# Attention b of a fused layer stack: VectorE's side pieces of a step placed ahead of that step's maxima

### What does this kernel compute?

```python
x = x + attn_a(_layernorm(x), ...)   # per-head softmax of k^T v, then q times it
x = x + ffn(_layernorm(x), ...)      # 8 experts, top 2 of a router, gelu, layer norm
x = x + attn_b(_layernorm(x), ...)
x = x + ffn(_layernorm(x), ...)      # same weights

def attn_b(x, Wq, Wk, Wv, Wo):       # 16 heads of 8, T = 512, causal
    q, k, v = x @ Wq.T, x @ Wk.T, x @ Wv.T
    logits = where(causal_mask, neg, einsum('bhqd,bhkd->bhqk', q, k) * Dh ** -0.5)
    attn = softmax(logits)           # the maximum of each row is subtracted
    return einsum('bhqk,bhkd->bhqd', attn, v) @ Wo.T
```

### Which lines change?

VectorE's instructions of a step are reordered; their number and operands stay. `maxima(s)` and, every fourth step, `spread_maxima` come after the step's pieces instead of ahead of them. `max_into_q` and `x3_sum` stay first in the step. The programs of the other engines are as before.

```diff
--- before.py
+++ after.py
@@ -1314,10 +1314,6 @@
                     max_into_q(n)
                 if r == 12 and 0 <= b - 1 < B:
                     x3_sum(b - 1)
-                if 0 <= s < NHEADS:
-                    maxima(s)
-                    if s % 4 == 3:
-                        spread_maxima(s // 4)
                 if 0 <= b + 1 < B:
                     if r in (2, 3):
                         combine(b + 1, r - 2)
@@ -1348,6 +1344,10 @@
                         router_2(B + b - 2)
                     if r == 4:
                         slots(B + b - 2, TURN)
+                if 0 <= s < NHEADS:
+                    maxima(s)
+                    if s % 4 == 3:
+                        spread_maxima(s // 4)
                 if s == NHEADS + 5:
                     early_tiles(TURN)
                 if s == NHEADS + 8:
```

### Where does the old version spend its time?

One profiled execution on the slowest core, in us unless ns is written; L12 is line 12 of the kernel. 1 busy time (PEld: TensorE's weight loads), 2 busy tenths in 40 slices (PEclk: granted clock), 3 DMA queues, 4 the chain that ended last, 5 costly groups with the idle time before them and its releaser, 6 DMA issues.

```text
span 1002.9 us, 19265 instructions
## 1 busy us (share of the span) xinstructions
PE 800.0 (80%) x5477; PEld 623.3 (62%) x5477; DVE 661.3 (66%) x3039; ACT 425.4 (42%) x910; POOL 414.9 (41%) x420
## 2 busy tenths in 40 slices
PE   2666740999999699899989899898998678999900
PEld 2444530999999456665656566565665567999800
DVE  3677661484564778888788979797875363444466
ACT  1332310444344155555555555555555333344313
POOL 7547675385564201004040321314032276555556
PEclk9868755899999599999999999999999898999955
DMA  2311115577775522212323231312210565777453
GB/s 66 106 39 44 38 44 174 183 227 238 245 233 195 168 85 84 75 54 95 96 80 99 61 122 43 122 47 88 65 44 14 178 207 173 234 239 232 144 163 99
DMA packets 80776, 123.96 MB, mean 124 GB/s; under 512 B 12384, under 2 KB 51296, under 8 KB 80672
## 3 DMA queue, kind: packets, MB, share of 16 engines
q1 hardware_dynamic: 60352, 57.66, 18.7%
q10 hardware_dynamic: 11232, 46.17, 14.7%
q0 software_dynamic: 9088, 18.89, 5.4%
HBM read 84.83 MB, written 37.85 MB: 122 GB/s over the span
## 4 chain that ended last, share of the span: by engine, by line
PE 64%; DVE 18%; issue 8%; POOL 3%; DMA 3%; ACT 2%; SPq 1%; ACTq 0%; DVEq 0%; POOLq 0%
PE bank L1474 14%; PE bank L1483 13%; PE bank L1570 7%; PE bank L1543 7%; PE bank L1555 6%; DVE masked L1223 4%; PE bank L1379 3%; PE bank L1387 3%; PE bank L1559 2%; PE bank L1465 2%; POOL xg L380 2%; DVE l_st L870 2%; PE bank L1420 1%; ACT arena L701 1%; DVE z_st L870 1%
## 5 line engine op out<-in xcount | busy, mean ns | idle before, releaser
L1223 DVE CUSTOM_DVE_ANT_0 masked<-bank,mask 128x512 bf16<-128x512 f32 (+3 forms) x512 | 223.0, 487 | 63.8 <-PE bank L1543 62.7
L701 ACT ACTIVATE arena<-bank 128x512 f32<-128x512 f32 (+1 forms) x392 | 200.5, 528 | 137.0 <-PE bank L1559 122.5
L701 ACT ACTIVATE scratch<-bank,arena 128x256 f32<-128x256 f32 x312 | 123.5, 474 | 171.3 <-PE bank L1474 164.6
L1543 PE MATMUL bank<-k_alone,q_stack 128*128 128x512 f32 (+3 forms) x512 | 175.5, 388 | 9.9 <-DMA k_alone<-k_rows 5.1
L1555 PE MATMUL bank<-q_stack,k_alone 128*128 128x512 f32 (+3 forms) x512 | 157.8, 350 | 4.6 <-ACT arena L701 2.5
L380 POOL DMA_INDIRECT xg<-H,slot x128 | 124.4, 972 | 89.4 <-DVE slot L982 54.3
L1483 PEld LDWEIGHTS bank<-arena,scratch 128*128 128x128 f32 x1248 | 151.6, 192 | 4.1
L1474 PE MATMUL bank<-arena 128*128 128x256 f32 x624 | 153.5, 390 | 0.0
L1483 PE MATMUL bank<-arena,scratch 128*128 128x128 f32 x1248 | 151.8, 275 | 0.0
L389 POOL DMA_INDIRECT yg<-arena,dest x104 | 100.4, 966 | 92.0 <-DVE row_share L1100 71.3
L1474 PEld LDWEIGHTS bank<-arena 128*128 128x128 f32 x624 | 116.4, 197 | 13.7 <-issue 0.2
(11 more groups left out here) (213 smaller groups left out, 1098.6 us busy)
## 6 DMA issues: line engine op xcount, KB each, us to landing
arena<-in_experts ACTq DMA_DIRECT2D x78, 578.0 KB, 3.9
arena<-xg SPq DMA_DIRECT2D x78, 132.0 KB, 3.1
q_stack<-q_rows SPq DMA_DIRECT2D x32, 256.0 KB, 2.6
k_alone<-k_rows SPq DMA_DIRECT2D x128, 64.0 KB, 2.5
yl<-yg SPq DMA_DIRECT2D x24, 256.0 KB, 3.6
k_rows<-parts SPq DMA_DIRECT2D x24, 256.0 KB, 2.4
q_rows<-parts SPq DMA_DIRECT2D x24, 256.0 KB, 2.2
xg<-pad_rows SPq DMA_DIRECT2D x16, 132.0 KB, 2.8
```

The source lines that it names most:

```text
L701: return nc.scalar.activation(out_, in_, fn, **kw).then_inc(S[name], 1)
L1223: nc.vector.tensor_tensor_reduce(out=masked[:, done[0] % 2, 0:m], in0=src[:, c:c + m], in1=mask[:, L - m:L], scale=1.0, scalar=NEG, op0=AL ...
L1543: ins = nc.tensor.matmul(ASK[u][:, c0:c0 + (qt + 1) * P], q_stack[:, n % RK, qt * P:(qt + 1) * P], k_alone[:, n % RK, h % 4, 0:(qt + 1) * ...
```

### How long did it take before?

| what | value |
|---|---|
| median time | 1007.96 us |
| profiled execution, its own time | 1004.67 us |
| its span | 1002.9 us |
| PE busy | 800.0 us (80%) |
| DVE busy | 661.3 us (66%) |
| ACT busy | 425.4 us (42%) |
| attention b, 440 to 795 us: PE busy, DVE busy | 317.24 us, 277.84 us |

### What was expected?

The prediction took VectorE's work between values blocks as the bound. Its terms, -0.8 + 0.5 + 1.2 = +0.9 us a batch over about 5 full batches, gave +4 us: 1011.5 us, range 1003 to 1017.

### Faster or slower?

Change in run time: +1.7%.

The changed kernel takes 1025.98 us (median of 3 runs, 1024.64 to 1027.23) against 1007.96 us: ratio 1.0174, 95% interval 1.015 to 1.0197. That is 18.0 us slower, outside the predicted range. The ratios in this document are taken over the runs in the fast state and differ by up to 0.0013 from those of the medians. The traced executions lie further apart than the medians, 1004.67 us and 1027.23 us: 22.6 us.

A forecast was written before the change was run, and what follows sets the result against it.

The forecast's parts named there:

- VectorE's pieces between values blocks set the time: Attention stage: VectorE's work between one values block and the next sets the time; its idle wait there was 42.1 us.
- Gain in steps 7 to 10: Step 7's l2 statistics go into slack, step 8's norm and the turn behind come earlier: about 0.8 us a batch gained.
- Loss of about 0.5 us by step 5: Step 3's sum (0.69 us) enters slack, but step 5's z norm (about 1.1 us) and the normalizing leave it.
- Loss of about 1.2 us by steps 12 to 14: VectorE idles about 1 us for q's low part; the l3 norm (1.11 us) precedes step 13's maxima: 1.2 us a batch.
- Sum of 0.9 us a batch: Whole batch: -0.8 + 0.5 + 1.2 = +0.9 us, counted for about 5 full batches of eight: +4 us.
- The other side, 1001 us: Earlier turns and filled idle gaps count fully, later maxima stay hidden: 1 us a batch faster; faster by over 0.2%: 0.25.

### Why was the prediction wrong?

The main cause of the measured 18.0 us is TensorE's clock. The new order gives TensorE more and other pauses (20 of 1 us and more in the attention stage, 12 before), and around them the granted clock falls from 1.00 to 0.50 for a while: in 11 places of the stage after the change, in 2 before. With the pauses filled by matmuls that do nothing, and VectorE's program untouched, the half clock was gone from that stage and the kernel took 1011.53 us, 14.4 us less than the 1025.98 us of the change.

The smaller part is the order itself, and it too is larger than forecast. Between the traced executions the stage grew by 21.2 us, of which about 13 us are half clock and about 8 us are order; this is an estimate from the distances between blocks of values with and without half clock. If the order costs the same 8 us in the medians, the clock has the other 10 of the 18.0 us.

- *VectorE's pieces between values blocks set the time, and each piece is charged to the block that its step belongs to* (a values block is TensorE's product of four heads' exponentials with v, at the ends of steps 2, 6, 10 and 14): this fits the full batches. At full clock (pauses filled) one of them took 55.93 us against 55.09 us before, 0.84 us more, where 0.9 us was forecast, and three shares of it came out near the forecast ones, as follows; the fourth, 0.16 us from step 14 to step 2, was not forecast.
- *Gain in steps 7 to 10, about 0.8 us a batch*: measured 0.96 us from step 6 to 10 (12.37 instead of 13.33 us).
- *Loss of about 0.5 us by step 5, whose z norm leaves the slack*: measured 0.40 us of order from step 2 to 6. But it also opens pauses of 0.66 and 1.71 us ahead of the logits of steps 5 and 6, and in four batches the clock fell behind the longer one. With the pieces of steps 5, 12 and 13 put back behind their maxima and the rest left ahead, the kernel took 1001.95 us, the fastest of all.
- *Loss of about 1.2 us by steps 12 to 14, from VectorE's idling for the low part of q in step 12 and from the l3 norm in step 13*: measured 1.24 us at full clock, but nearly all of it by the second. Moving the low part of q alone made the kernel faster (1004.36 us against 1008.19 us): VectorE idled 0.94 us for it, but the turn that waits for it came earlier and the maxima of step 13 still nearly in time (TensorE waited 0.19 us for them). Moving the normalizing and the l3 norm of step 13 alone cost 10.1 us (1018.25 us) and 1.16 us of order a batch: they stand ahead of the maxima that free the next logits.
- *Sum of 0.9 us a batch, about 5 full batches, so +4 us, 1011.5 us*: this is the step that failed, in both of its factors. It took every matmul at the duration that it had before: the longer waits were foreseen, but not that matmuls behind them would run at 1.2 GHz. The projection of v took 2.02 instead of 1.11 us and a values block 3.01 instead of 2.36 us; such places cost 15.6 us after and 2.6 us before. The kernel before had shown the warning: behind its 2.09 us pause at step 13 of one batch the logits took 0.78 instead of 0.48 us. And the count of batches was too small. The loss at steps 12 to 14 comes in all eight batches (0.9 us in the first, 1.24 us in the next six, 1.5 us in the last), the gain of 0.96 us in six only, so the order costs about 8 us and not 4. (Five times 0.9 is also 4.5, which would give 1012.5 us.)
- *The other side, 1001 us, by earlier turns and filled idle time*: such gains exist. They show from step 6 to 10, with the low part of q alone moved, and with the pieces of all steps but 5, 12 and 13 moved. In the full change they were outweighed.

The Trainium skill, TensorE: Matmul & The Clock Gate, section Part 1: The HAM clock gate, says that the activity gate lets TensorE run at either 1.2 or 2.4 GHz and nothing between, depending on how busy it has been. The traces agree: in slices of 1 us the attention stage shows 0.50 or 1.00, and other values only in the first and last slice of a half-clock stretch. The same page, section A second HAM failure mode: psum-queue depth-cycling, tells of a kernel whose short and frequent idles between groups of matmuls make the clock go back and forth. The traces agree that short idles can do it, here with another cause: pauses of 1.07 and 1.70 us in which TensorE waits for VectorE.

What stays open: which pattern of pauses brings the fall. The kernel before has twelve pauses of 1 us and more, most of 1.74 or 2.1 us, and the clock fell at two of them; the changed kernel has twenty, most of 1.07 or 1.71 us, and it fell at eleven. With the norm of step 13 alone ahead, pauses of 1.74 and 1.10 us left the clock at 1.00 up to the next values block in five of batches 1 to 6 (distance from the block of step 10 to that of step 14: 17.06 to 17.09 us); with the low part of q ahead as well, pauses of 1.06 and 1.70 us brought it down in five of these six (18.28 to 18.47 us). Each count is from one traced execution.

### What carries over to other kernels?

A pause of TensorE has two prices: its length, and the matmuls behind it if the granted clock falls. When a reordering adds pauses of TensorE (here of 1.1 and 1.7 us) to a stage in which it is busy otherwise, look in the trace for places where the clock already falls at such a pause, and price one of them for each new pause as an upper bound: here two such places cost 0.90 and 1.69 us before, and eleven cost 1.4 us each after. Count separately in how many batches a loss and a gain apply. When two engines hand work to each other, put side pieces ahead of the hand-over only in the steps whose hand-over has slack; here that was worth 0.6% where the blanket change cost 1.7%.

### What did the runs show of the hardware?

The clock can fall after the pause, well into continuous work. In one batch of the changed kernel TensorE waited until 545.35 us, did 1.9 us of matmuls at full clock, and then ran at half from about 547.2 us (stretches of 545 to 547 us: 1.00; 547 to 549 us: 0.55). In all eleven places of this kernel the fall came up to 2.0 us after TensorE had resumed. It is no rule: with the pieces of steps 12 and 13 alone moved, three of eight falls came 0.1 to 0.5 us before the end of a pause. The loss then shows on instructions that wait for nothing and have no part in the change, such as the projection of v. Adding 30 useless matmul instructions to a batch (6 + 4 + 10 + 10) shortened the changed kernel by 14.4 us.
